# Three reorderings in a fused graph layer: the setup, the first chunk's scatter addresses, and the place of one product in the feature loop

## What was changed

1. Setup: the weights of `wproj` and `wgT` are loaded and split first, so that the space they leave is free for the first rows; the first norm (`norm_stats(0)` to `norm_put(0, 0)`) runs on VectorE while TensorE does the bias product of Wqkv; the rest of the histogram follows it. The edge chain, the block table and the W1 bias product move behind the first transposes, into the q part of chunk 0; splitting W1 and W2 moves between chunk 0's q and k, and k and v.
2. Chunk 0's addresses are made in three parts (after 4, 8 and 16 rank steps) instead of one, and the scatters wait for each part.
3. In phase A the `g` product of a pair stands between the first two and the last two feature tiles.

```diff
+RANK_Q0, RANK_K0 = {}, {0: 0, 1: 1, 2: 2, 3: 3}
+ADDR_PARTS = (4, 8, 16)
 MM_A = order_of(some("q") + some("k") + some("v")
-                + [u for h in range(PAIRS) for u in [("e", 4 * h + t) for t in range(NT)] + [("g", h)]])
+                + [u for h in range(PAIRS) for u in [("e", 4 * h), ("e", 4 * h + 1), ("g", h), ("e", 4 * h + 2), ("e", 4 * h + 3)]])
...
             sp.dma_start(srci, cols(src)).then_inc(loaded_edges, 16)
-            sp.dma_start(raw_at(0, KB, 3 * D), wide(wqkv)).then_inc(loaded_w, 16)
+            sp.dma_start(raw_at(QKV_AT, KB, 3 * D), wide(wqkv)).then_inc(loaded_q, 16)
+            sp.dma_start(raw_at(PROJ_AT, KB, D), wide(wproj)).then_inc(loaded_p, 16)
...
+            sp.wait_ge(first_low, 1)
+            sp.dma_start(xz, x_v[:, 0, :, :]).then_inc(x_loaded, 16)
...
+            for k, (w, at) in enumerate(((wproj_s, PROJ_AT), (wg_s, WG_AT), (wqkv_s, QKV_AT))):
+                pool.wait_ge(weights_high, k + 1)
+                high = flat(w[:, 0])
+                low(flat(w[:, 1]), raw[:, at:at + (3 if k == 2 else 1) * KB * D], high)
+            pool.wait_ge(counted, BLOCKS)
...
             for c in range(COLS):
-                if c % CCOLS == 0:
-                    hold(pool, addr_made, c // CCOLS + 1)
+                if c % CCOLS == 0 and c:
+                    hold(pool, addr_made, c // CCOLS + len(ADDR_PARTS))
+                if c < CCOLS and c // SORT_COLS in (0,) + ADDR_PARTS and c % SORT_COLS == 0:
+                    hold(pool, addr_made, ((0,) + ADDR_PARTS).index(c // SORT_COLS) + 1)
...
                 for part, to, bias, u0 in (("q", qT, bq, 0), ("k", kT, bk, 4)):
+                    if part == "k" and first:
+                        first_weights()
...
                 if first:
+                    second_weights()
                     act.wait_ge(dve_setup, CHAIN_DONE)
...
-            edge_chain()
             norm_stats(0)
             norm_root(0)
+            dve.wait_ge(first_low, 2)
             norm_put(0, 0)
             bias_sums()
-            tile_blocks()
+            one_blocks(HIST_SPLIT, BLOCKS // OHB)
             for k in range(KB):
                 zt_low_a(0, 0, k)
-            flush_plan()
+            edge_chain()
+            tile_blocks()
...
+                if first:
+                    addresses(0, ADDR_PARTS[0], 1)
                 if not last:
                     norm_put(i + 1, 1 - par)
                 for r in RANK_V:
                     rank(i, r)
+                if first:
+                    addresses(ADDR_PARTS[0], ADDR_PARTS[1], 2)
...
                 for h in range(PAIRS):
-                    if h:
-                        g_low(h - 1)
-                        rank(i, RANK_E[h - 1][1])
                     maxima(h, 0)
                     maxima(h, 1)
+                    rank(i, RANK_E[h][0])
                     if h >= 2:
                         kv_add(i, h - 2)
...
+                    g_low(h)
                     maxima(h, 2)
                     maxima(h, 3)
-                    rank(i, RANK_E[h][0])
-                rank(i, RANK_E[PAIRS - 1][1])
-                g_low(PAIRS - 1)
+                    rank(i, RANK_E[h][1])
...
+                        if first and part == "q" and j in (0, 2, 3):
+                            (whole_tiles, None, passed_blocks, second_bias)[j]()
...
                 for h in range(PAIRS):
-                    for t in range(0, NT, 2):
+                    def half_features(t):
                         features(e_banks(i, NT * h + t), lambda tt, rows, p: kT[rows, p, h, (t + tt) * P:(t + tt + 1) * P])
+                    half_features(0)
                     rank(i, RANK_E[h][0])
                     bank = a_bank(("g", h), i)
                     mm3(bank, [(both(zT[par], k, slice(h * P, (h + 1) * P)), both(wg_s, k, al)) for k in range(KB)])\
                         .then_inc(mm_full, 1)
                     rank(i, RANK_E[h][1])
+                    half_features(2)
                     if h:
                         kv_product(i, h - 1)
```

More of the change, by code:

```diff
@@ L267, in build @@
         w2_raw = arena[:, KP_AT:KP_AT + JB * D]
-        srci = lay(COLS, dt=I32); ewf = lay(COLS)
-        hi_i = srci
-        hl = ewf.bitcast(F16).rearrange("p (h c) -> p h c", h=2)
+        srci = lay(COLS, dt=I32); lanei = lay(COLS, dt=I32)
+        hi_i = ohb[:, 2:4, :].rearrange("p b c -> p (b c)").bitcast(I32)
+        hl = ohb[:, 0:2, :]
         tile_i = lay(SUP, SUPERS, dt=I32)
@@ L277, in build @@
         bucket0 = lay(COLS, dt=F16); bias_raw = lay(D)
-        lanei = brow[:, :, :].rearrange("p r n -> p (r n)").bitcast(I32)
+        ewf = brow[:, :, :].rearrange("p r n -> p (r n)")
         w1_raw = w2_s[:, :, :, :].rearrange("p h k n -> p (h k n)").bitcast(F32)
@@ L345, in build @@
         AGG_CREDIT = BLOCKS * 16
-        LOADS_W = 4 + 8
-        CHAIN_SUPN, CHAIN_PASSED, CHAIN_BIAS, CHAIN_DONE = 1, 2, 3, 4
+        LOADS_Q, LOADS_W = 1 + 8, 3
+        CHAIN_BIAS, CHAIN_SUPN, CHAIN_PASSED, CHAIN_MINS, CHAIN_DONE = 1, 2, 3, 4, 5
+        PROJ_AT, WG_AT, QKV_AT, PM_AT = 0, KB * D, 2 * KB * D, 5 * KB * D
         def hold(eng, s, value):
@@ L422, in _ @@
+            sp.dma_start(raw_at(WG_AT, KB, D), wide(wgT)).then_inc(loaded_w, 16)
+            sp.wait_ge(consts_made, PBD_CLEARED)
+            sp.dma_start(raw[0:DH, PM_AT:PM_AT + NF], pmat).then_inc(loaded_w, 16)
+            sp.dma_start(raw[DH:P, PM_AT + NF:PM_AT + 2 * NF], pmat).then_inc(loaded_w, 16)
             sp.wait_ge(slots_cleared, 1)
             sp.dma_start(slots_d.rearrange("(p t) f -> p t f", p=P), slots[:, 0:TILES, :]).then_inc(zeroed, 16)
-            sp.dma_start(raw_at(KB * 3 * D, KB, D), wide(wgT)).then_inc(loaded_w, 16)
@@ L425, in _ @@
[L425 to L428, removed]
+            sp.dma_start(bias_raw[0:2, :], bqkv[2 * D:3 * D].partition_broadcast(2)).then_inc(loaded_w2, 16)
+            sp.dma_start(bias_raw[32:34, :], fb2.partition_broadcast(2)).then_inc(loaded_w2, 16)
+            sp.dma_start(w1_raw.rearrange("p (k n) -> p k n", k=KB), wide(w1)).then_inc(loaded_w2, 16)
@@ L434, in _ @@
[L434 to L440, removed]
+            sp.wait_ge(xn_made, 1)
+            sp.dma_start(xn_v[:, 0, :, :], xn).then_inc(xn_stored, 16)
@@ L455, in _ @@
             load_first(0)
-            sp.wait_ge(xn_made, 1)
-            sp.dma_start(xn_v[:, 0, :, :], xn).then_inc(xn_stored, 16)
+            sp.wait_ge(recs_made, 3)
+            sp.dma_start(brow[:, 0, :], bproj.partition_broadcast(P)).then_inc(brow_loaded, 16)
+            sp.dma_start(brow[:, 1, :], b2.partition_broadcast(P)).then_inc(brow_loaded, 16)
             sp.wait_ge(za_full, KB)
@@ L582, in const @@
                 made[0] += 1
-            const(g.memset(raw[:, KB * 4 * D:KB * 4 * D + 2 * NF], 0.0))
+            const(g.memset(raw[:, PM_AT:PM_AT + 2 * NF], 0.0))
             assert made[0] == PBD_CLEARED
@@ L615, in _, with low @@
             assert made[0] == ALL_CONSTS
+            flat = lambda w: w.rearrange("p k n -> p (k n)")
+            def low(to, of, high):
+                g.tensor_tensor(to, of, high, ALU.subtract).then_inc(first_low, 1)
+            for k, (w, at) in enumerate(((wproj_s, PROJ_AT), (wg_s, WG_AT), (wqkv_s, QKV_AT))):
[3 more added lines that the diff above has]
+            pool.wait_ge(counted, BLOCKS)
+            pool.wait_ge(weights_high, 4)
+            low(pbd[:, 1, :], raw[:, PM_AT:PM_AT + 2 * NF], pbd[:, 0, :])
             pool.wait_ge(recs_loaded, 32)
@@ L623, in _ @@
             pool.wait_ge(lanes_made, 1)
[L625 to L635, removed]
             pool.wait_ge(weights_high, 5)
@@ L670, in weights @@
                 a.activation(to, of, ACT.Copy, scale=scale).then_inc(s, 1)
+            flat = lambda w: w.rearrange("p k n -> p (k n)")
+            proj_raw, wg_raw = raw[:, PROJ_AT:WG_AT], raw[:, WG_AT:QKV_AT]
+            act.wait_ge(loaded_p, 16)
+            a.activation(proj_raw, proj_raw, ACT.Copy, scale=WS).then_inc(scaled, 1)
+            act.wait_ge(scaled, 1)
+            weights(flat(wproj_s[:, 0]), proj_raw, weights_high, 1.0)
             act.wait_ge(loaded_w, 16 * LOADS_W)
-            c0, c1 = KB * 3 * D, KB * 4 * D
@@ L673, in _ @@
-            flat = lambda w: w.rearrange("p k n -> p (k n)")
+            a.activation(wg_raw, wg_raw, ACT.Copy, scale=WS).then_inc(scaled, 1)
+            act.wait_ge(scaled, 2)
+            weights(flat(wg_s[:, 0]), wg_raw, weights_high, 1.0)
             act.wait_ge(pe_bias, 1)
             for k in range(KB):
-                part = raw[:, k * 3 * D:(k + 1) * 3 * D]
+                part = raw[:, QKV_AT + k * 3 * D:QKV_AT + (k + 1) * 3 * D]
                 a.activation(part, part, ACT.Copy, scale=g1w[:, k:k + 1]).then_inc(scaled, 1)
-            a.activation(raw[:, c0:c1], raw[:, c0:c1], ACT.Copy, scale=WS).then_inc(scaled, 1)
@@ L680, in _ @@
[L680 to L686, removed]
-            act.wait_ge(scaled, KB + 2)
@@ L688, in _ @@
```

(121 more changed lines are left out.)

17 lines of the change are left out of this document (5 added, 12 removed).

## What the kernel has to compute

```python
x, src, dst, edge_weight        # (8192, 512) f32; 131072 edges, sorted by dst
xn = layernorm(x)
# 1. graph part
h = xn @ weight.T
agg = segment_sum(edge_weight[:, None] * h[src_or_col], dst_or_row, 8192)
# 2. attention block on xn, 8 heads of 64, random features
z = layernorm(xn) * g1 + be1
q, k, v = split(z @ Wqkv + bqkv)
phi = lambda t: exp(t @ Pmat - rowmax(t @ Pmat)) / 16
kv, ksum = phi(k).T @ v, phi(k).sum(rows) + 1e-6
mix = xn + (phi(q) @ kv / (phi(q) @ ksum)) @ Wproj + bproj
mix = mix + gelu(layernorm(mix) * g2 + be2 @ W1 + b1) @ W2 + b2
# 3. triangular FFN over the columns
x = x + agg + mix
out = x + gelu(layernorm(x) @ tril(F1) + fb1) @ tril(F2) + fb2
```

## Baseline

| | |
|---|---|
| median of 3 runs | 3734.89 us (3729.76 to 3740.14) |
| profiled execution | 3739.67 us, its span 3737.9 us |
| TensorE matmul busy | 3449.3 us, 92% |
| VectorE busy | 2426.1 us, 65% |
| GpSimd busy | 2204.3 us, 59% |
| ScalarE busy | 1213.2 us, 32% |
| mean granted TensorE clock | 0.964 of full speed |

### Profiler output for the unedited kernel

How to read it: one execution, slowest core, us unless ns; L and a number is a source line. 1 busy time by engine, 2 the same in 40 slices (tenths; PEclk the granted TensorE clock), 3 DMA queues, 4 the chain that set the end, 5 groups by cost and what they waited for, 6 DMA issues and landing times.

```text
span 3737.9 us, 80087 instructions
## 1 busy us (share of the span) xinstructions
PE 3449.3 (92%) x20662; PEld 1768.1 (47%) x20662; DVE 2426.1 (65%) x5410; ACT 1213.2 (32%) x2195; POOL 2204.3 (59%) x2219
## 2 busy tenths in 40 slices
PE   6799999999999999799999999999999999999899
PEld 3454555554454545443444344444444444444555
DVE  7755555555555554367777776777777777775776
ACT  2334333333333333122222221222222211222786
POOL 4137777777777777765667666666666666661000
PEclk7799999999999999799999999999999999999999
DMA  3211111111111110166767677767766776763453
GB/s 133 62 58 47 48 48 48 59 59 48 59 48 59 48 47 25 47 212 188 226 214 224 196 225 228 212 200 229 229 201 209 220 225 205 227 207 131 148 198 140
DMA packets 243610, 526.79 MB, mean 141 GB/s; under 512 B 78388, under 2 KB 78516, under 8 KB 238968
## 3 DMA queue, kind: packets, MB, share of 16 engines
q0 software_dynamic: 124928, 303.70, 28.0%
q1 hardware_dynamic: 91704, 155.89, 11.7%
q10 hardware_dynamic: 26688, 63.97, 4.9%
HBM read 418.74 MB, written 104.66 MB: 140 GB/s over the span
## 4 chain that ended last, share of the span: by engine, by line
PE 60%; DVE 14%; issue 12%; DMA 6%; ACT 3%; DVEq 2%; SPq 2%; POOL 1%; ACTq 0%; POOLq 0%
PE ps L1494 19%; PE ps L1593 7%; PE ps L1682 6%; PE ps L1772 5%; PE ps L1691 5%; PE ps L1828 3%; PE ps L1905 3%; DMA arena<-in_x 2%; PE ps L1758 2%; DVE nmax L1299 2%; DMA arena<-h_d,slots 2%; PE ps L1511 2%; DMA agg_d<-arena 1%; PE ps L1569 1%; DVE slots L1097 1%
## 5 line engine op out<-in xcount | busy, mean ns | idle before, releaser
L652 POOL DMA_INDIRECT arena<-h_d,slots x1152 | 1141.1, 991 | 634.9 <-issue 319.5
L644 POOL DMA_INDIRECT slots_d<-edge x1024 | 1006.2, 983 | 432.8 <-issue 335.9
L1227 DVE SCALAR_TENSOR_TENSOR arena<-arena,keep,ps 128x512 f32<-128x512 f32 x576 | 428.4, 744 | 210.0 <-PE ps L1682 121.2
L1682 PE MATMUL ps<-arena 128*64 128x512 f16 x3456 | 467.1, 386 | 52.7 <-DVE arena L1216 43.7
L1494 PE MATMUL ps<-arena 128*128 128x512 f16 x1536 | 367.0, 394 | 30.5 <-ACT arena L750 29.0
L1494 PE MATMUL ps<-arena,w_s 128*128 128x512 f16 x1536 | 360.2, 386 | 23.8 <-DVE arena L1379 22.4
L1216 DVE SCALAR_TENSOR_TENSOR arena<-lane_ids,slots 128x128 f16<-128x128 f32 x1156 | 351.9, 346 | 0.2 <-DVE slots L1395 0.2
L1691 PE MATMUL ps<-w_s,arena 128*128 128x512 f16 x1536 | 349.4, 380 | 1.2 <-DVE arena L1379 1.2
L1682 PEld LDWEIGHTS ps<-arena 128*64 128x64 f16 x3456 | 155.2, 109 | 280.4 <-DVE arena L1216 107.5
L780 ACT ACTIVATE arena<-ps 128x512 f32<-128x512 f32 x256 | 138.5, 594 | 436.5 <-PE ps L1763 436.5
L1593 PE MATMUL ps<-arena 128*128 128x65 f32 x2048 | 265.4, 292 | 11.7 <-DVE kv L1121 11.7
(11 more groups left out here) (239 smaller groups left out, 4538.4 us busy)
## 6 DMA issues: line engine op xcount, KB each, us to landing
arena<-h_d,slots POOLq DMA_INDIRECT x1152
agg_d<-arena SPq DMA_DIRECT2D x129, 128.0 KB
arena<-in_x SPq DMA_DIRECT2D x16, 1024.0 KB
xn_d<-arena SPq DMA_DIRECT2D x16, 1024.0 KB, 4.3
qT_d<-arena SPq DMA_DIRECT2D x16, 1024.0 KB, 3.9
h_d<-arena SPq DMA_DIRECT2D x16, 1024.0 KB
slots_d<-edge POOLq DMA_INDIRECT x1024
arena<-in_x ACTq DMA_DIRECT2D x16, 1024.0 KB, 11.5
```

The lines of the kernel that those rows point to most:

```text
L644: pool.indirect_dma_start(out=slots_d, out_offset=bass.IndirectOffsetOnAxis(ap=addr[:, c:c + 1], axis=0), in_=rec[:, c, :], in_offset=None ...
L652: pool.indirect_dma_start(out=ring[:, gr % GS, t, :], out_offset=None, in_=h_d, in_offset=bass.IndirectOffsetOnAxis(ap=slots[:, gr * GT + ...
L1227: vec.scalar_tensor_tensor(acc[:, k % AR, :], acc[:, (k - 1) % AR, :], keep[:, bass.ds(s, 1)], ps[:, SEG0 + k % 2, :], ALU.mult, ALU.add). ...
L1682: ins = mm(ps[u * LANES:(u + 1) * LANES, SEG0 + k % 2, :], oh[:, k % 2 * SUP + u, p, :], ring[:, gr % GS, k % GSUP * SUP + u, q * D:(q + 1 ...
```

## Measured

Change in run time: -0.68%.

| | before | after |
|---|---|---|
| median of 9 runs | 3735.67 us (3729.76 to 3742.16) | 3708.73 us (3698.89 to 3723.19) |
| profiled execution's span | 3737.9 us | 3703.7 us |
| mean granted TensorE clock | 0.964 | 0.962 |
| TensorE matmul busy | 3449.3 us | 3446.6 us |

The ratio is 0.9932, 95% interval 0.9916 to 0.9947: faster by 27 us, where about 80 were forecast.

A forecast was written before the change was run, and what follows sets the result against it. The prediction took TensorE to bound the kernel; 64 us from phase A's reorder and 16 us net from the setup made 80 us, giving 3655 us, 8 times in 10 within 3632 and 3690.

The forecast's parts named there:

- The order saves 4 us in each of 16 chunks, 64 us: Phase A: the graph product between the feature halves finds its bank free and covers exponentials; 4 us off each chunk, 64 us.
- The setup brings 13 to 20 us net: Setup before the first q product: work leaves this stretch, part returns inside chunk 0; net 13 to 20 us, taken as 16.
- the forecast's own terms: Setup's 34.4 us before the first q product: norm, chain and 13.2 us W1 bias product leave, about 3 us remain.
- its 5 us: Chunk 0: some 5 us come back while ScalarE splits W1 and W2 there, besides the bias product's 13.2 us.
- The first scatter at 175 us plus 1342 us of own work puts the last one near 1517: GpSimd's scatters: first moves from 239 to about 175 us, last near 1517; phase B's second chunk from 1625 to about 1545.
- So 80 us should arrive whole: Whole kernel: scatters and gathers follow in time for phase B's second chunk, so the full 80 us are gained.
- The strongest counter-case: Chunk 0 holds first scatters at 239 us or later, GpSimd sets phase B's start, phase A's gain is lost: about 3740 us.

## Afterwards

### Why the prediction was right in direction and three times too large

The main cause of the measured gain is the reorder in phase A. Before, TensorE waited 54.1 us over 15 chunks for the exponential that freed the bank of the graph product `g`; after, it waits for none, and chunks 1 to 15 take 1219.5 instead of 1267.9 us. The reorder alone, on the old setup, gave 3706 us against 3736 (ratio 0.9914); the new setup with the old order gave 3740 (ratio 1.0017), nothing. The main cause of what is missing from the forecast is that GpSimd's scatters did not follow: phase B's second chunk needs all of them, and TensorE waited 15.6 us there.

- **"The order saves 4 us in each of 16 chunks, 64 us": right mechanism, too large.** It is 3.2 us a chunk (48.4 over 15). The forecast took 4 of the 4.5 us that the feature part of one chunk idled as saved. But the waits for `g`'s bank were 3.6 us a chunk, and TensorE's waits for ranks (the small products of the edge sort) grew from 13.5 to 20.2 us over the 15 chunks.
- **"The setup brings 13 to 20 us net": mis-sized.** The first q product did come 28.7 us sooner, about as the forecast's own terms say. But chunk 0 grew by 21.6 us, so 7.1 were left, with the reorder's part of chunk 0 in them. With the reorder alone chunk 1 began at 235.8 us, with the whole change at 236.4 (at 231.4 with chunk 0's addresses in one part): beside the reorder the setup brought between nothing and 4 us. The W1 bias product in chunk 0 (11.6 us) had been counted. What had not been seen is most of a wait of 9.4 us for a rank, whose reduction stands on VectorE behind the low half of k. ScalarE's split of W1 held back the high half until 156.8 us, which the forecast had in its 5 us; VectorE stood waiting for a load until 158.7; and a subtraction on GpSimd, for W1's low half, ran from 155.8 to 163.8. With the load issued 28.6 us earlier, VectorE's low half took 7.35 us instead of 2.41 and the wait remained 9.37. Without both, from these rows and the 0.69 us that this low half takes elsewhere, I estimate a wait of about 3 us; no run shows it.
- **"The first scatter at 175 us plus 1342 us of own work puts the last one near 1517": wrong, and the step that failed.** The sum took 1024 scatters as one stream that never lacks addresses. The stream began at 191.0 us, not 175, and its own work was 1340. But GpSimd finished chunk 0's 64 columns at 273.5 us, and chunk 1's addresses came at 315.2, one whole chunk behind. From there 960 scatters ran without a further wait of note and ended at 1572.7. The bound is the moment of chunk 1's addresses plus 960 times 1.31 us; before the change they came at 325.6 us, so that moment moved by 10.4 us only. The last scatter itself moved by 31.9 us (1603.3 to 1571.4), since before the change GpSimd waited for most later chunks' addresses too and now it does not. With chunk 0's addresses in one part the first scatter came 37 us later (228.4), the last one 3 us sooner (1568.5), the time was 3710 us. The three parts bought nothing.
- **"So 80 us should arrive whole": wrong by that bound.** Phase A ended 55.5 us sooner, the gathers of the sorted rows did not follow as far; TensorE waits 15.6 us for the first of them. With 45 of the 1024 scatters left out that wait was gone and the time 3687 us against 3731 (ratio 0.9881 instead of 0.9932). With the same scatters left out and a load moved in the setup, the wait was gone too and the ratio 0.9903, so of these 15.6 us the gain of the whole kernel is not clear of the spread between executions. Making the addresses of every chunk in two parts also removed the wait, but cost 14.5 us of waits for VectorE in phase A and ended at 3703 us.
- **The strongest counter-case** had the first scatters held at 239 us or later, GpSimd's pace setting phase B's start, and about 3740 us. Its mechanism came true and its price did not. With the reorder alone the first scatter came at 232.8 us, the stream ran on without a wait of note, TensorE waited 9.4 us for its gathered rows, and the time was 3706 us. By the forecast's own 1342 us of work, a start at 239 puts the last scatter at 1581, 23 us before its end in the kernel before: a late first scatter could not take the whole gain back.

The forecast counted 80 us, the profiled executions differ by 34.2. Of the 45.8 between, 15.8 lie in phase B up to its second chunk (the wait for gathered rows), 12.9 in setup and chunk 0 (20 counted, 16 of the setup and 4 of the order; 7.1 came), 11.6 in chunks 1 to 15 (60 counted, 48.4 came) and 5.5 behind the start of phase B's second chunk. This last part is not explained. TensorE is busy as long in it as before (2002.5 and 2001.3 us); its later waits for gathered rows are 4.6 us longer in this profile. The same stretch took 2110 and 2111 us in the two kernels with the old setup, 2115 to 2116 in five of the six with the new one and 2103 in the sixth; with the new setup and the old order it took 2116 without longer waits for rows. So some 5 us may belong to the setup, and no run shows how. The median moved 7 us less than the profiled execution, within the spread of the changed kernel's runs (24 us).

### What to carry to other kernels

For a stream that is fed in batches, don't add its own work to its first start: take for each batch the moment that its input is ready plus the work still left behind it, and keep the latest of these sums. Feeding the first batch sooner is worth nothing while the second one's input stays where it was. Work moved off the setup into the steady part must be checked there for what runs beside it, above all a long GpSimd operation beside short VectorE ones.

### What the hardware showed that I had not expected

While GpSimd's subtraction of 128x4096 elements ran (7.93 us), a VectorE subtraction with two SBUF inputs that takes 0.69 us alone took 2.41 or 7.35 us, according to when it began, and ended 0.55 us behind it both times; a second such case is a comparison of 0.42 us that took 6.97 and ended 0.3 us behind the subtraction for W2 (182.1 to 190.0 us). A reduction that reads PSUM kept its 0.69 us beside it (at 182.7 us). In the first of these stretches the batch statistics with one f32 input still took their usual 2.47 us.

```profile
182.06 7.95 POOL L619 TENSOR_TENSOR w_s<-arena,w_s 128x4096 f16<-128x4096 f32 x1 [18.29 <-ACT w_s L670]
...
183.32 6.97 DVE L1095 TENSOR_TENSOR slots<-slots,block_ids 128x512 f16<-128x512 f16 x1
...
190.21 0.68 DVE L1104 TENSOR_REDUCE slots<-ps 128x4 f32<-128x512 f32 x1
```

The Trainium skill's page "SBUF — State Buffer", section "Terms", says that VectorE and GpSimd share a port pair that is locked for a whole instruction, so that the loser blocks fully. This case's traces agree for VectorE operations with two SBUF inputs: 7.35 and 6.97 us instead of 0.69 and 0.42, each ending 0.3 to 0.6 us behind the GpSimd operation.
